# Two banded-attention layers as one program per engine, sequences one slot apart

## The chip, the cores and the metric

One Trainium2 chip; the kernel runs on all eight of its cores, two of the sixteen sequences on each. The cores don't exchange anything. The metric is the device time of the slowest core, in microseconds (us).

## What is computed

An input of 16 x 256 x 128 float32 (sequence, token, feature) goes through eight residual blocks, `x = x + block(layernorm(x))`: a hybrid of attention and a state-space scan, a stack of two windowed layers, causal attention, the same stack of two windowed layers again, causal attention with rotary positions, a mixture of experts, a random-feature attention, and the mixture again. The change touches only the stack of two windowed layers, which is computed twice with the same weights. One of its layers, cut to what matters (8 heads of 64, window 64):

```python
h = shift_token(x)                      # the second half of the features comes from the token before
q, k, v = split(h @ wqkv, 3)
q, k = l2norm(q) * qs, l2norm(k) * ksc
q, k = rotary_xpos(q, k)                # q * cos * scale + rotate_half(q) * sin * scale; k with 1 / scale
o = local_attention(q, k, v)            # token i sees tokens i-64 to i; softmax of 8 * q.k
x = x + o @ wo
h = shift_token(x)
h = (h - mean(h)) / sqrt(var(h) + 1e-5) * lg + lb
a, g = split(h @ w1 + b1, 2)            # hidden width 341
x = x + (a * gelu(g)) @ w2 + b2
```

## The kernel before

A core holds its 512 tokens feature by token: 128 partitions are the features, 256 columns are one sequence. X is the residual, Y the stack's own running sum, H the shifted copy of Y, Z a normed copy. Each stage is a block of its own with one instruction list per engine, and semaphores order the lists; at the end of a block all engines meet. Every engine works its list strictly in order, so what stands behind a waiting instruction waits too.

`l0_ffn` (L1682) is the stack: a norm of X into Y and H (`norm_stage`, L151), and then, for each of the two layers, `window_attention_stage` (L1249), `norm_stage` with weights into Z, and `gated_mlp_stage` (L927). All of these take both sequences together.

`window_attention_stage` works with four head pairs (`g`) per sequence; a pair of heads fills the 128 partitions, and 512 columns hold its queries and its keys. PE projects a pair (L1321). ACT copies even pairs out of PSUM (L1460) and squares them (L1461, L1464), DVE copies odd ones (L1539). PE sums the squares of each head and spreads the sum over its 64 rows in one product with a 128x128 matrix (L1329); DVE clips it (L1543), ACT turns it into an inverse norm with Ln and Exp (L1469, L1471). SyncE swaps the halves of each head by DMA (L1678), POOL multiplies the swapped copy by the sine table (L1637), DVE the straight one by the cosine table (L1549). Their sum is made by DVE for the first sequence (L1559) and by POOL for the second (L1643); DVE multiplies by the inverse norm (L1563), and POOL writes a bfloat16 copy ("low", L1648).

Then come eight rounds, one per sequence and head pair. In a round PE multiplies the low copies to get scores (`maxima`, L1354 to L1360), DVE reduces them to row maxima (L1570), PE transposes these (`turn`, L1368), ACT negates them into shifts (L1502); PE computes the true scores in float32 and adds the shifts and the band mask (`scores`, L1378 to L1391), ACT takes the exponential (L1479), PE multiplies by the values and by ones (`values`, L1407, L1411), ACT makes the reciprocal with Ln and Exp (L1492, L1494), DVE normalizes (L1576). The maxima and the value results have two sets of banks each, so that the maxima of round n + 2 and the scores of round n stand side by side in PE's list. After the last round PE mixes the heads (L1420) and DVE adds to H and Y (L1583, L1587).

The order inside each engine's list is written out by hand, at the end of each engine's function. PSUM has eight banks of 512 float32 columns, and which step may take a bank is settled by waits on the step that last read it. ACT holds one table of functions at a time: the norm loads the one with Gelu behind its last Exp, the network loads the other back (L115).

## Time and profile before

| | us |
|---|---|
| median of 3 runs (1011.51 to 1017.5) | 1015.78 |
| the profiled execution | 1016.92 |
| its span, on the slowest core | 1015.1 |
| spans of the eight cores | 1004.7 to 1015.1 |
| PE busy in the span | 782.1 |
| DVE busy | 557.8 |
| ACT busy | 508.5 |
| POOL busy | 295.6 |

A span goes from the first to the last instruction of a core. Busy time is the time in which an engine had an instruction under way. "PEclk" in the profile is the share of TensorE's full clock that was granted. An operation of the timeline that stands as "x4" is four instructions in a row; a float32 product is two instructions on PE, so x4 is two products. L-numbers are lines of the kernel before.

### The profile page before, as it was taken

What the parts mean: (1) busy time and instruction counts of PE and PEld (TensorE: products, weight loads), DVE (VectorE), ACT (ScalarE), POOL (GpSimd) and SP (SyncE); (2) the same over time, 40 slices, a digit from 0 to 9 for tenths busy, and PEclk for the clock granted to TensorE, in tenths of its full rate; (3) what the DMA queues carried; (4) which work ended last, traced back from release to release, by engine and by line L of the source; (5) the groups of instructions that cost most, each with busy time, mean ns of one, the idle gap of its engine ahead of it and who ended that gap; (6) DMA issues with size and microseconds to landing.
All of it is one profiled execution on the core that took longest, in us unless ns stands there. A gap on an engine that the chain in (4) does not pass through costs nothing. (4 is left out here: it accounts for less than half of the span.)

```text
span 1015.1 us, 15858 instructions; the slowest of 8 cores (1004.7 to 1015.1 us)
## 1 busy us (share of the span) xinstructions
PE 782.1 (77%) x5948; PEld 524.3 (52%) x5948; DVE 557.8 (55%) x885; ACT 508.5 (50%) x940; POOL 295.6 (29%) x217
## 2 busy tenths in 40 slices
PE   4777278877867887897688787887779799676997
PEld 2444145555546465465444455645554487433785
DVE  1771489999944944853442773683353344154334
ACT  3444377878834654553444554564345371233830
POOL 0375078887820630550010370270010000000000
PEclk8777658898889998897888999899798799798898
DMA  9400211111020200300000300200400020000200
GB/s 283 145 2 1 67 39 34 25 30 40 7 101 18 66 2 5 78 2 1 0 1 1 73 12 1 63 21 2 170 1 1 1 85 0 1 1 1 67 19 11
DMA packets 20236, 37.48 MB, mean 37 GB/s; under 512 B 3904, under 2 KB 15808, under 8 KB 19392
## 3 DMA queue, kind: packets, MB, share of 16 engines
q1 hardware_dynamic: 20160, 36.46, 12.3%
q8 instruction: 48, 0.79, 0.3%
q14 instruction: 28, 0.23, 0.1%
HBM read 25.37 MB, written 1.61 MB: 27 GB/s over the span
## 5 line engine op out<-in xcount | busy, mean ns | idle before, releaser
L2685 POOL TENSOR_TENSOR arena<-arena 128x1024 f32<-128x1024 f32 x56 | 130.7, 2353 | 62.6 <-ACT arena L2595 62.6
L2668 DVE TENSOR_TENSOR_SCAN arena<-banks,arena 128x1024 f32<-128x1024 f32 x64 | 142.1, 2274 | 8.6 <-ACT banks L2589 8.0
L1637 POOL TENSOR_TENSOR arena<-arena 128x512 f32<-128x512 f32 x32 | 51.3, 1603 | 113.9 <-DMA arena<-arena 113.8
L2589 ACT ACTIVATE banks<-banks 128x1020 f32<-128x1020 f32 x64 | 64.5, 1008 | 30.4 <-PE banks L2485 29.6
L2485 PE MATMUL banks<-arena 128*128 128x255 bf16 x256 | 47.7, 319 | 32.0 <-DVE arena L2668 30.6
L442 DVE TENSOR_REDUCE arena<-banks 128x4 f32<-128x1024 f32 (+1 forms) x48 | 49.8, 1046 | 38.1 <-PE banks L429 32.5
L1140 ACT ACTIVATE arena<-banks,arena 128x256 f32<-128x256 f32 x128 | 56.0, 473 | 25.7 <-PE banks L1099 25.5
L203 ACT ACTIVATE arena<-banks 128x256 f32<-128x256 f32 x30 | 11.5, 384 | 112.0 <-PE banks L184 111.5
L2595 ACT COPY arena<-banks 128x512 f32<-128x512 f32 x112 | 60.5, 598 | 11.9 <-PE banks L2503 11.8
L2503 PE MATMUL banks<-arena,w_ssm_scan 96*128 96x256 bf16 x256 | 47.5, 318 | 18.2 <-ACTq L2165 13.3
L1109 PE MATMUL banks<-arena 128*128 128x256 f32 x256 | 61.3, 397 | 0.0
L1099 PE MATMUL banks<-Z,arena 128*128 128x256 f32 x256 | 60.6, 395 | 0.0
L761 ACT ACTIVATE arena<-banks 128x1024 f32<-128x1024 f32 (+1 forms) x48 | 40.4, 879 | 33.8 <-PE banks L675 24.4
L1109 PEld LDWEIGHTS banks<-arena 128*128 128x128 f32 x256 | 50.7, 199 | 8.7 <-issue 1.3
L1099 PEld LDWEIGHTS banks<-Z,arena 128*128 128x128 f32 x256 | 50.8, 199 | 8.0 <-issue 0.6
L1196 DVE TENSOR_TENSOR arena<-arena 128x256 f32<-128x256 f32 x128 | 43.3, 420 | 19.3 <-DMA arena<-scratch_g 19.3
L493 PE MATMUL banks<-arena 128*128 128x256 bf16 x288 | 41.0, 305 | 14.2 <-DVE arena L548 14.2
L2485 PEld LDWEIGHTS banks<-arena 128*128 128x128 bf16 x256 | 22.7, 109 | 53.7 <-DVE arena L2668 46.8
L1648 POOL TENSOR_TENSOR arena<-arena,w_constants 128x512 bf16<-128x512 f32 x32 | 36.6, 1143 | 32.6 <-DVE arena L1563 32.6
L1321 PE MATMUL banks<-H,w_l_ffn 128*128 128x256 f32 x128 | 34.9, 428 | 10.5 <-PEq L176 6.6
L2503 PEld LDWEIGHTS banks<-arena,w_ssm_scan 96*128 96x128 bf16 x256 | 29.0, 114 | 26.5 <-DVE banks L2639 14.0
L493 PEld LDWEIGHTS banks<-arena 128*128 128x128 bf16 x288 | 30.8, 109 | 22.6 <-DVE arena L548 15.2
(313 smaller groups left out, 1655.0 us busy)
## 6 DMA issues: line engine op xcount, KB each, us to landing
arena<-arena SPq DMA_DIRECT2D x48, 128.0 KB, 2.3
arena<-in_l_ffn SPq DMA_DIRECT2D x1, 4197.0 KB, 15.9
arena<-scratch_g SPq DMA_DIRECT2D x16, 256.0 KB, 5.6
w_l_ffn<-in_l_ffn SPq DMA_DIRECT2D x1, 3863.5 KB, 32.4
arena<-in_term_picks SPq DMA_DIRECT2D x2, 1536.0 KB, 13.0
arena<-arena SPq DMA_DIRECT2D x32, 64.0 KB, 2.0
w_l_attn_a<-in_l_attn_a SPq DMA_DIRECT2D x1, 1573.5 KB, 12.8
w_ssm_scan<-in_ssm_scan SPq DMA_DIRECT2D x1, 1545.5 KB, 21.8
```

What stands on the lines that cost most here:

```text
L442: return dve.tensor_reduce(to, banks[:, :, :, 0:look_keys(n, causal)], AX_X, ALU.max)
L493: last = pe.matmul(bank(s, b, n)[:, h * SEQ:(h + 1) * SEQ], sel[s][:, 2 * n + h, part, :], low[s][b][part], start=(part == 0), stop=(part ...
L1099: pe.matmul(hbank[f], w1[:, e, f * 128:(f + 1) * 128], z[:, cols(i, u)], start=True, stop=True)\
L1109: last = pe.matmul(obank[u], w2[:, e, f, :], hid[u, e][:, f, :], start=False, stop=(e == EXPERTS - 1 and f == 3))
L1140: act.activation(hid[u, e][:, f, :], hbank[f], ACT.Relu, bias=b1[:, e, f:f + 1])\
L1637: pool.tensor_tensor(half[b][:, g, :], half[b][:, g, :], sin_w, ALU.mult).then_inc(sides[b].sem, 1)
L2485: last = pe.matmul(decay_bank[n % 2][:, i // 2, i % 2 * SEQ + 1:i % 2 * SEQ + SEQ], selected[dg][:, d * 128:d * 128 + 128], DS[par][:, d / ...
L2503: last = pe.matmul(ring(t, n, half)[:, i * SEQ:i * SEQ + SEQ], pick[0:96, d * 128:d * 128 + 128], US[par][0:96, :], start=True, stop=True)
L2589: act.activation(bank, bank, ACT.Exp).then_inc(decayed.sem, 1)
L2595: act.copy(buffer_of(t, n)[:, half * 512:half * 512 + 512], ring(t, n, half)).then_inc(copied.sem, 1)
L2668: dve.tensor_tensor_scan(own(n), line(decay_bank[n % 2]), own(n), 0.0, ALU.mult, ALU.add)\
L2685: pool.tensor_tensor(four(h[par][:, m * 1024:m * 1024 + 1024]), four(buffer_of(t, n)), Bs[par].unsqueeze(1).to_broadcast([128, 4, SEQ]), A ...
```

## The change

`l0_ffn`, its two attention stages, its norms and its networks become one block, `windows_stage`. A slot is one layer of one sequence; the slots run in the order (layer 0, sequence 0), (0, 1), (1, 0), (1, 1), and the four rounds of a slot follow those of the slot before. While a slot's rounds run, each engine's list holds between them the tail of the past slot (mixing, sum, norm, network, sum) and the head of the next (projections, squares, inverse norms, rotation).

In a slot's loop the tail stands first, beside the slot's rounds 0 to 2; the next heads' projections begin behind round 3's maxima, and the last two rounds stand between the steps of their chain. There is one pair of banks for maxima and one bank for value results in place of two each; maxima of round n + 1 wait for the shifts of round n, and values of round n for the normalization of round n - 1. Three banks are handed round among all other products in the order of a list (`uses`), each waiting for the last read of the use three places before.

The sums of squares are made with a 128x32 matrix into 32 rows of one shared bank per pair, so that one clip, one Ln and one Exp serve all four pairs (four of each before); a new product with a 32-row matrix spreads the inverse norms over 128 rows again, and DVE reads them from PSUM. DVE now squares the odd pairs itself, right behind its copy, makes the rotation's sum of pair 0 and the low copy of pair 0; POOL makes the other sums and low copies. The buffer of squares is shared by the two sequences. Both layers' cosine and sine tables are kept. The table of Gelu is loaded and the other loaded back once per slot, eight loads per stage in place of four.

```diff
 TINY_SCALE = 2.0 ** 20
 
 
-def window_attention_stage(k, name, src, y, w, tables, shifted):
+def windows_stage(k, name, w):
...
+    together = ((0,), (1,), (2, 3))
...
+    sq = [pairs(take(4 * BANK), 4)] * BATCH
...
+    score_bank, max_bank, value_bank = k.psum[:, 2:4, :], k.psum[:, 4:6, :], k.psum[:, 6, :]
+    turn_bank = max_bank[:, :, 320:448]
+    free_banks = (0, 1, 7)
+    uses = [("enter", 0, b) for b in seqs]
+    uses += [("g", (0, 1), 0), ("bc", (0, 0), 0), ("bc", (0, 0), 1), ("g", (0, 1), 1), ("g", (0, 1), 2), ("g", (0, 1), 3),
+             ("bc", (0, 0), 2), ("bc", (0, 0), 3), ("v", (0, 0), 0), ("v", (0, 0), 1), ("ss", (0, 1), 0),
+             ("bc", (0, 1), 0), ("bc", (0, 1), 1)]
+    for n, own in enumerate(slots[1:]):
+        past, after = slots[n], slots[n + 2] if n < 2 else None
+        uses += [("bc", own, 2), ("bc", own, 3), ("mix", past, 0), ("v", own, 0), ("v", own, 1), ("norm", past, 0)]
+        uses += [("m", past, p) for p in range(3)] + [("out", past, 0)]
+        if after:
+            uses += [("g", after, g) for g in groups] + [("ss", after, 0), ("bc", after, 0), ("bc", after, 1)]
+    uses += [("mix", slots[3], 0), ("norm", slots[3], 0)] + [("m", slots[3], p) for p in range(3)] + [("out", slots[3], 0)]
+    place = {use: n for n, use in enumerate(uses)}
+    assert len(place) == len(uses)
+    first_heads = {("g", (0, 0), g): 2 + g for g in groups} | {("ss", (0, 0), 0): 6}
+
+    def bank(*use):
+        return k.psum[:, first_heads[use] if use in first_heads else free_banks[place[use] % 3], :]
...
+    def last_read(use):
+
+        what, at, n = use
+        if what == "enter":
+            return entered["dve"].sem, entered["dve"].at(f"y{n}")
+        source, step = {"g": (rotated, f"sq{n}") if n % 2 else (squares, f"sq{n}"), "ss": (rotated, "clip"),
+                        "bc": (rotated, f"qk{n}"), "v": (values_kept, "v"), "mix": (added, "own"), "norm": (added, "z"),
+                        "m": (added, f"hid{n}"), "out": (added, "sum")}[what]
+        return source[at].sem, source[at].at(step)
...
+            def sum_squares(at):
+
+                to = bank("ss", at, 0) if at == (0, 0) else freed("ss", at, 0)
+                pe.wait_ge(squares[at].sem, squares[at].at("sq2"))
+                pe.wait_ge(rotated[at].sem, rotated[at].at("sq3"))
+                for g in groups:
+                    last = pe.matmul(to[rows(g), :], head_sum, sq[at[1]][:, g, :], start=True, stop=True)
+                last.then_inc(projected[at].sem, 1)
+
+            def broadcast(at, pair):
+
+                to = [freed("bc", at, g) for g in pair]
+                pe.wait_ge(squares[at].sem, squares[at].at("exp"))
+                for g, own in zip(pair, to):
+                    pe.matmul(own, spread[rows(g), :], root[at[1]][rows(g), :], start=True, stop=True)\
+                        .then_inc(projected[at].sem, 1)
...
+            first, second = slots[0], slots[1]
             for g in groups:
-                project(0, g)
-            for pair in ((0, 1), (2, 3)):
-                for g in pair:
-                    sum_squares(0, g)
-                for g in pair:
-                    project(1, g)
+                project(first, g)
+            project(second, 0)
+            sum_squares(first)
+            broadcast(first, (0, 1))
+            project(second, 1)
+            project(second, 2)
             maxima(0)
-            sum_squares(1, 0)
-            sum_squares(1, 1)
+            project(second, 3)
             turn(0)
-            for n in rounds:
+
+            scores(0)
+            maxima(1)
+            broadcast(first, (2, 3))
+            project_values(first)
+            turn(1)
...
+            for s in (1, 2, 3):
+                n, own, past = 4 * s, slots[s], slots[s - 1]
                 scores(n)
-                if n == 0:
-                    maxima(1)
-                    sum_squares(1, 2)
-                    sum_squares(1, 3)
-                if n < BATCH:
-                    project_values(n)
-                if n + 1 < len(rounds):
-                    turn(n + 1)
-                if n + 2 < len(rounds):
-                    maxima(n + 2)
-                if n:
-                    values(n - 1)
-            mix(0)
-            values(rounds[-1])
-            mix(1)
+                maxima(n + 1)
+                broadcast(own, (2, 3))
+                mix(past)
+                project_values(own)
+                center(past)
+                turn(n + 1)
+                scores(n + 1)
+                variance(past)
+                maxima(n + 2)
+                values(n)
+                turn(n + 2)
+                for part in range(3):
+                    hidden(past, part)
+                scores(n + 2)
+                output(past)
+                maxima(n + 3)
+                values(n + 1)
+                turn(n + 3)
+                if s < 3:
+                    after = slots[s + 1]
+                    for g in groups:
+                        project(after, g)
+                scores(n + 3)
+                if s < 3:
+                    sum_squares(after)
+                values(n + 2)
+                if s < 3:
+                    broadcast(after, (0, 1))
+                values(n + 3)
+                if s < 3:
+                    maxima(n + 4)
+                    turn(n + 4)
+            mix(slots[3])
+            center(slots[3])
+            variance(slots[3])
+            for part in range(3):
+                hidden(slots[3], part)
+            output(slots[3])
...
+            for s in (1, 2, 3):
+                n, own, past = 4 * s, slots[s], slots[s - 1]
                 exponential(n)
-                if n == 0:
-                    root(1, 0)
-                if n < BATCH:
-                    keep_values(n)
-                if n + 1 < len(rounds):
-                    shifts(n + 1)
-                if n:
-                    reciprocal(n - 1)
-                if n < 3:
-                    root(1, n + 1)
-            reciprocal(rounds[-1])
+                square(past)
+                shifts(n + 1)
+                keep_values(own)
+                deviation(past)
+                exponential(n + 1)
+                reciprocal(n)
+                shifts(n + 2)
+                gates(past)
+                exponential(n + 2)
+                shifts(n + 3)
+                if s < 3:
+                    after = slots[s + 1]
+                    copy_square(after, 0)
+                    reciprocal(n + 1)
+                    copy_square(after, 1)
+                else:
+                    reciprocal(n + 1)
+                exponential(n + 3)
+                if s < 3:
+                    inverse_norms(after)
+                reciprocal(n + 2)
+                reciprocal(n + 3)
+                if s < 3:
+                    shifts(n + 4)
+            square(slots[3])
+            deviation(slots[3])
+            gates(slots[3])
...
+            def unit_vectors(at, g):
+                b = at[1]
+                if g:
+                    dve.wait_ge(sides[at].sem, sides[at].at(f"add{g}"))
+                else:
+                    dve.wait_ge(rotated[at].sem, rotated[at].at("add0"))
+                dve.wait_ge(projected[at].sem, projected[at].at(f"bc{g}"))
+                if g == 0:
+                    dve.tensor_tensor(qkb_flat[b][:, 0:BANK], raw[b][:, 0, :], bank("bc", at, 0), ALU.mult)\
+                        .then_inc(rotated[at].sem, 1)
+                    dve.wait_ge(rotated[at].sem, rotated[at].at("low0"))
+                dve.tensor_tensor(raw[b][:, g, :], raw[b][:, g, :], bank("bc", at, g), ALU.mult)\
+                    .then_inc(rotated[at].sem, 1)
 
             def reduce(n):
...
+            copy_raw(first, 1)
+            copy_raw(first, 3)
+            cosine(first, 0)
+            clip(first)
+            rotate_first(first)
+            unit_vectors(first, 0)
+            cosine(first, 1)
+            unit_vectors(first, 1)
             reduce(0)
+            copy_raw(second, 1)
+            cosine(first, 2)
+            cosine(first, 3)
             reduce(1)
+            unit_vectors(first, 2)
+            unit_vectors(first, 3)
+            copy_raw(second, 3)
+            weigh_tables(1)
+            reduce(2)
+            cosine(second, 0)
+            clip(second)
+            rotate_first(second)
+            normalize(0)
...
+            for s in (1, 2, 3):
+                n, own, past = 4 * s, slots[s], slots[s - 1]
+                reduce(n + 1)
+                unit_vectors(own, 2)
+                unit_vectors(own, 3)
+                add(past)
+                reduce(n + 2)
+                norm_out(past)
+                normalize(n)
+                gated(past)
+                sum_out(past)
+                reduce(n + 3)
+                if s < 3:
+                    after = slots[s + 1]
+                    copy_raw(after, 1)
+                    normalize(n + 1)
+                    copy_raw(after, 3)
+                    cosine(after, 0)
+                    clip(after)
+                    rotate_first(after)
+                    normalize(n + 2)
+                    unit_vectors(after, 0)
+                    cosine(after, 1)
+                    unit_vectors(after, 1)
+                    reduce(n + 4)
+                    normalize(n + 3)
+                    cosine(after, 2)
+                    cosine(after, 3)
...
+            for at in slots:
+                pool.wait_ge(cleared.sem, cleared.at(11 if at[0] else 7))
+                sine(at, 0)
+                sine(at, 1)
+                add(at, 1)
+                low(at, 1)
+                sine(at, 2)
+                add(at, 2)
+                sine(at, 3)
+                add(at, 3)
+                low(at, 2)
+                low(at, 3)
...
-    g["head_sum"] = (feature[:, None] // 64 == feature[None, :] // 64).astype(f)
+    g["head_sum"] = (feature[:, None] // 64 == np.arange(32)[None, :] % 2).astype(f)
+    g["head_spread"] = (feature[:, None] % 32 == feature[None, :] // 64).astype(f)
...
-        l0_ffn(k, f"ffn{n}", weights.get("l0_ffn"))
+        windows_stage(k, f"ffn{n}", weights.get("l0_ffn"))
```

## Rows read from the trace of the kernel before

**Rows 1.** The page, its first line.
```profile
span 1015.1 us, 15858 instructions; the slowest of 8 cores (1004.7 to 1015.1 us)
```

**Rows 2.** Stretches: us, busy PE, PEld, DVE, ACT, POOL (instructions), PEclk, DMA share, GB/s.
```profile
322.10:384.10 62.00, 52.29 (x376) 34.01 (x376) 41.04 (x68) 33.66 (x64) 27.03 (x20) 0.94 0.15 35
384.10:390.20 6.10, 3.61 (x8) 2.06 (x8) 1.65 (x4) 3.76 (x7) 0.00 (x0) 0.72 0.00 0
316.40:482.10 165.70, 135.08 (x848) 89.33 (x848) 98.47 (x172) 85.51 (x162) 55.01 (x41) 0.90 0.11 26
559.30:719.00 159.70, 128.41 (x848) 85.44 (x848) 98.39 (x172) 85.25 (x162) 54.57 (x41) 0.95 0.12 27
```

**Rows 3.** Timeline of the first stack's start: start us, us, engine, line, operation [idle before].
```profile
319.81 0.85 DVE L232 TENSOR_TENSOR H<-banks,arena 64x256 f32<-64x256 f32 x2
...
322.19 5.38 PE L1321 MATMUL banks<-H,w_l_ffn 128*128 128x256 f32 x16 [3.29 <-PEq L176]
...
323.62 0.59 ACT L1460 COPY arena<-banks 128x512 f32<-128x512 f32 x1 [3.38 <-PE banks L1321]
...
324.11 0.60 ACT L1461 ACTIVATE arena<-banks 128x512 f32<-128x512 f32 x1
...
328.25 1.27 POOL L1637 TENSOR_TENSOR arena<-arena 128x512 f32<-128x512 f32 x1 [11.71 <-DMA arena<-arena]
...
339.81 0.44 PE L1368 MATMUL banks<-w_constants,arena 128*128 128x128 f32 x2 [1.29 <-DVE arena L1570]
```

**Rows 4.** Timeline: products back to back, and one round in the steady state.
```profile
329.12 1.89 PE L1321 MATMUL banks<-H,w_l_ffn 128*128 128x256 f32 x8
...
330.85 1.88 PE L1329 MATMUL banks<-arena,w_l_ffn 128*128 128x512 f32 x4
...
365.55 0.47 ACT L1502 ACTIVATE arena<-banks,w_constants 128x256 bf16<-128x256 f32 x1
...
365.69 0.76 PE L1407 MATMUL banks<-arena 128*64 128x192 f32 x8
...
365.79 0.89 DVE L1570 TENSOR_REDUCE arena<-banks 128x2 f32<-128x256 f32 x2 [0.80 <-PE banks L1360]
...
366.92 0.60 PE L1378 MATMUL banks<-arena 64*128 64x192 f32 x4
...
367.04 0.38 ACT L1492 ACTIVATE arena<-banks 128x256 f32<-128x256 f32 x1 [1.02 <-PE banks L1411]
...
367.45 0.42 ACT L1494 ACTIVATE arena<-arena 128x256 f32<-128x256 f32 x1
...
369.03 0.76 PE L1407 MATMUL banks<-arena 128*64 128x192 f32 x8
```

**Rows 5.** Timeline of PE in another stage, line 690 and what follows.
```profile
76.08 1.07 PE L690 MATMUL banks<-arena 128*32 128x256 f32 x16
77.08 0.39 PE L659 MATMUL banks<-arena 64*128 64x256 bf16 x3
```

**Rows 6.** Lines L1549 and L1576: duration ns min/median/max, first to last start.
```profile
L1549 DVE TENSOR_TENSOR arena<-arena x32: 675/1145/1755, 329.9 to 676.1; 128x512 f32<-128x512 f32 x32
...
L1576 DVE TENSOR_TENSOR arena<-banks,arena x32: 410/425/426, 357.2 to 700.1; 128x256 f32<-128x256 f32 x32
```

**Rows 7.** Groups by line, 316 to 482.5: xcount, busy us, mean ns, idle before.
```profile
L1637 POOL TENSOR_TENSOR arena<-arena 128x512 f32<-128x512 f32 x16 | 25.9, 1618 | 57.0 <-DMA arena<-arena 56.9
...
L1471 ACT ACTIVATE arena<-arena,w_l_ffn 128x512 f32<-128x512 f32 x16 | 11.6, 722 | 0.5
...
L1469 ACT ACTIVATE arena<-arena 128x512 f32<-128x512 f32 x16 | 9.9, 622 | 2.5 <-DVE arena L1543 2.5
...
L997 DVE SCALAR_TENSOR_TENSOR arena<-banks,w_l_ffn,arena 128x256 f32<-128x256 f32 x8 | 3.9, 484 | 7.8 <-PE banks L962 5.7 <-ACT arena L982 2.0
...
L982 ACT ACTIVATE arena<-banks,w_l_ffn 128x256 f32<-128x256 f32 x8 | 3.8, 473 | 7.2 <-PE banks L960 7.2
...
L115 ACT ACT_TABLE_LOAD x4 | 5.1, 1283 | 0.1
```

More of the change, by code:

```diff
@@ L1449, in _ @@
-            mix(0)
-            values(rounds[-1])
-            mix(1)
+            scores(0)
[3 more added lines that the diff above has]
+            turn(1)
+            sum_squares(second)
+            scores(1)
+            maxima(2)
+            values(0)
+            turn(2)
+            broadcast(second, (0, 1))
+            scores(2)
+            maxima(3)
+            values(1)
+            turn(3)
+            scores(3)
+            values(2)
@@ new lines, in _ @@
+            for what in ("sq", "ln", "exp"):
+                for b in seqs:
+                    enter(what, b)
+            first, second = slots[0], slots[1]
+            copy_square(first, 0)
+            copy_square(first, 1)
+            copy_square(second, 0)
+            inverse_norms(first)
+            copy_square(second, 1)
+            shifts(0)
+            exponential(0)
+            keep_values(first)
+            shifts(1)
+            exponential(1)
+            inverse_norms(second)
@@ L1625, in _ @@
-            add(0)
-            normalize(rounds[-1])
-            add(1)
-            dve.wait_ge(added.sem, added.at(f"own{BATCH - 1}"))
+            unit_vectors(first, 2)
[7 more added lines that the diff above has]
+            normalize(0)
+            unit_vectors(second, 0)
+            cosine(second, 1)
+            reduce(3)
@@ new lines, in _ @@
+            normalize(1)
+            unit_vectors(second, 1)
+            cosine(second, 2)
+            cosine(second, 3)
+            normalize(2)
+            reduce(4)
+            normalize(3)
+            for s in (1, 2, 3):
[26 more added lines that the diff above has]
+                    cosine(after, 3)
+                else:
+                    normalize(n + 1)
+                    normalize(n + 2)
+                    normalize(n + 3)
```

537 lines of the change are left out of this document (314 added, 223 removed).

## The prediction

> **What bounds the kernel now.** The page first: the span is 1015.1 us [rows 1], the profiled execution 1016.92, so 1.8 us lie around the span. Eight stages share it, so I went to the view of stretches and cut it at the stages that the change rewrites [rows 2]. The windowed layers run twice, 316.4 to 482.1 and 559.3 to 719.0: 165.7 and 159.7 us, 162.7 in the mean, 325.4 together. Nothing else is touched. The two runs of this one program differ by 6.0 us: 0.90 of the clock was granted in the first and 0.95 in the second, on levels of 1.2 and 2.4 GHz. In an attention part of 62 us PE is busy 52 and POOL 27; in the norm behind it POOL does nothing, DVE and PE little. Then the order of time inside a layer [rows 3]: from the first projection (322.19) to the first turned maxima (339.81) 17.6 us pass, a chain over ACT, the swap DMAs (copied out at 324.21, sine at 328.25: 4.0 us), POOL and DVE. Once it runs, a round repeats every 3.34 us (365.69 to 369.03) with PE going from one product to the next [rows 4]. So a layer is bound by PE for some 14 us, by chains for the rest.
>
> **PE's work after, per slot (one layer of one sequence).** Four float32 products of 256 columns take 1.73 us before the next line starts (329.12 to 330.85), 0.43 each; two of 512 columns 1.88 with a tail of 0.16, 0.86 each [rows 4]. A slot has 8 projections 3.45, values 1.72, four rounds 13.4, mixing 1.73, centre and variance 0.86, hidden 2.6, output 1.3. The four sums of squares were 3.4; each now has 32 output columns and its own quarter of a bank's rows. Line 690, with 128x32 weights, did eight 256-column products in 1.00 us, which one after another would take 3.45 [rows 5]. So I take 0.87; the other end is 3.4. New are four spreads from 32 rows to 128 columns, 512 columns each. No row has that shape; line 1378's pair on 64 rows each took 0.60 with its tail for 192 columns, where one product alone is 0.32 plus 0.16 [rows 4]. So a pair costs 0.86 to 1.72, and I take 0.86, since it goes to two banks like line 1378's. Sum 27.6 us a slot, 110 a stage: if nothing waited, a third of the stage would go.
>
> **What waits.** Each engine runs one list in order, so I followed the longest chain through a steady slot (the third; t = 0 where PE starts the scores of its round 0). Prices are from [rows 3, 4, 6, 7], 0.03 to 0.06 us from engine to engine, 0.2 from a last product's start to its reader.
> - POOL holds the start: low copy of pair 1 (from -1.2) 1.0, sine 1.6, 0.3 until DVE's cosine, add 1.6, sine 1.3, add 1.3: till 6.0. DVE: unit vectors 0.69, the two shifted sums of the past slot 0.85: 7.7. The second value projection and the centring wait for these; PE's own work up to there ends at 5.4.
> - Centre 0.43, ACT's square 0.38 (PE's turn beside it) and shifts 0.47: 9.3. Rest of the scores 0.52, variance 0.43, maxima 0.62, values 1.23: 12.2.
> - ACT: reciprocal 0.83, shifts 0.47, table load 1.28, three gates 1.45: 16.4. DVE's gate 0.48, PE's three output products, begun at 16.6 behind the scores, seen at 18.1. DVE's three sums 1.45, row maxima 0.89, turn 0.31: 20.9.
> - Four projections 3.45, copy and square of the last on DVE 1.4: 26.1. Sums 0.87: 27.1. DVE's cosine, held by the swap (landed 26.4) and slowed by POOL's sine, ends at 28.1; clip 0.69, Ln 0.62, Exp 0.72: 30.2. Reciprocal 0.83, normalize 0.42, two products of 0.69: 33.0. Cosine 0.68, POOL's add 1.3, unit vectors 0.69, row maxima 0.89, turn 0.31: 37.0.
>
> So a steady slot takes 37 us for 27.6 of PE. The norm and the network are moved beside the rounds, but not hidden: from 7.7 to 20.9 they are links of the chain, since DVE's next row maxima and ACT's next shifts are queued behind them. In the second slot POOL is 3.7 us further on, which leaves 1.0 less: 36.
>
> First slot, with the entry: norm to H 4.4 (316.4 to 320.7); projections 5.3, one half-clock stretch in them as now; copies and squares till 11.3; sums, clip, Ln, Exp, spread till 15.8; two products 1.4, cosine 0.7, add 1.3, unit vectors 0.7, row maxima and turn 1.3: 21.2; scores till 22.5. Then PE stands from 24.0 to 29.6: the value projection needs the bank of the second sequence's last projection, which DVE squares only behind the first's last unit vectors, and these wait for five POOL operations. Values 1.9, kept 1.2, turn, shifts and scores 1.4, maxima and row maxima 1.6: 35.7. Cosine, clip, Ln, Exp 3.0, spread and scores 2.0, two rounds 3.9: 44.6. Unit vectors, two cosines beside POOL, normalize 4.0, values and turn: 50.
>
> Last slot with the drain: as the steady one to its last turn (20.1, as layer 1 adds once), rounds out 5.9, then in line mix 1.9, sum 1.0, centre, square, variance 2.0, Ln to Z 1.8, hidden 2.8, gate to end 2.1: 37.6.
>
> Sum 50 + 36 + 37 + 37.6 = 160.6. Off: neighbours on one engine start about 0.1 before the one ahead ends (323.62 + 0.59 against 324.11 [rows 3]), five on the chain of a slot: -2. On: the clock. Behind the present drain 0.72 was granted [rows 2]; after the change PE stands 5.6 us in the first slot and 3.3 before each slot's last turn. That costs nothing where PE next waits for POOL anyway, and 6.5 a stage (1.5 in the first slot, 0.7 in each other, the rest in the drain) where it doesn't: I take 2. So 160.6 a stage, 2.1 less than 162.7, 4.2 in all: 1012.7 for the profiled execution. That lay 1.1 above the median of the runs shown, 1015.78: **1012 us**.
>
> Costed at nothing: weighing the second layer's tables (1.4 us of DVE) in the first slot's wait, 1.4 once if that goes; the loads back to the exponential's table, as PE reaches the scores behind them 6 us later, 1.28 a slot if not; SP's swaps, 12 a slot at 0.6, 7.4 of 37 us, no slot's behind another's.
>
> A rule of the Trainium skill on the cosine. A DVE product of two SBUF operands took 0.68 to 1.75 us, half of them over 1.14, as POOL ran; one with a PSUM operand 0.41 to 0.43 always [rows 6]. "SBUF — State Buffer", section "Who interferes with whom", says that of two such instructions the second waits out the first. The trace agrees in kind; by the rule the cosine issued beside the sine ends 0.3 later in each slot, some 1 us a stage, and the sum would be 1014.
>
> **Rivals.**
> - Faster: the links overlap more than my series, above all POOL's line. Its operations take 1.27 alone [rows 3] and 1.62 in the mean [rows 7]; the unit vectors now read PSUM and may leave POOL alone, and then the values, sums and centring move up. At 47, 33, 34 and 36 a stage is 150 us, 25 less in all: 991. For it: PE has only 27.6 us of work a slot. Against: each link is a wait or a queue in the program.
> - Slower: the clock. PE's place is the start of each slot, behind the idle 3.3 us, and the drain. If these run at 1.2 GHz, mixing and projections double on the chain: 3 us in each of three slots, 2 in the fill, 2 in the drain, 13; less the 2 counted and 3 that POOL's line hides, 8 a stage: 1028. It decides once a stage is granted under 0.88. For it: 0.72 behind today's drain [rows 2]. "TensorE: Matmul & The Clock Gate" in the Trainium skill, section "What's actually happening", calls the low level the default, which activity lifts. Against: today's runs wait as often, and were granted 0.90 and 0.95 [rows 2].
> - The change doesn't do what it says: sums and spreads run one after another. 2.6 a slot on the sums, 0.8 on the spreads, 13 a stage: 1038. Line 690 speaks against it [rows 5].
>
> **Chances.** The forecast, with its own range of 1003 to 1021: 0.42; faster rival 0.28; slower 0.26; the last 0.04. Half a per cent is about what a measurement can tell from no change here; around the median its bounds are 1010.7 and 1020.9. Of the forecast's chance 0.14 lies under them, 0.25 between, 0.03 over; of the slower rival's 0.04 lies between. Faster 0.14 + 0.28 = 0.42; same 0.25 + 0.04 = 0.29; slower 0.03 + 0.22 + 0.04 = 0.29. The range leaves out the far ends of both rivals: 986 to 1032.
>
> **What would show it.** In the profile after: 36 to 38 us between the output sums of successive slots; 50 us from the entry to the scores of round 4; PE idle 5 to 6 us ahead of the first value projection and some 3 ahead of each slot's last turn, released there by DVE's row maxima; POOL's add as what DVE's unit vectors wait for; four sums in 0.9 us; a granted clock of 0.90 to 0.95 in the stage. I am wrong if a slot takes under 35 or over 39 us, and my chain is wrong if PE's long waits stand elsewhere.

## The result: slower by about 1.2 per cent

The changed kernel took 1026.6 us in the median of six runs (1023.6 to 1028.6). Against the kernel before, run beside it, that is a ratio of 1.0117, with a 95% interval of 1.009 to 1.0145: slower, where 1012 us was forecast, with "faster" as the likeliest outcome (0.42). On the chips used later some cores were granted no more than 0.81 of the clock through much of a stage (core 6 of `fill_first`: 179.3 us at 0.78), so stage lengths below leave such executions out, and beside the ratio, which is of the slowest core and still holds some of them, stands the median span over all cores of the same runs.

The time went into the stage that the change rewrites. Stretches of the profile after, slowest core, cut at the first scores of rounds 4, 8 and 12 (that is, at the slots), then both executions of the stage whole, which answer to [rows 2]. Columns: stretch, its length, the busy time of each engine with instructions, granted clock, DMA share, GB/s:

```profile
core 7: us, PE busy (x) PEld busy (x) DVE busy (x) ACT busy (x) POOL busy (x), PEclk, DMA share, GB/s
317.80:372.80 55.00, 41.92 (x232) 23.49 (x232) 31.47 (x57) 17.44 (x35) 20.71 (x17) 0.78 0.16 39
372.80:408.20 35.40, 29.90 (x221) 19.17 (x220) 19.29 (x38) 17.37 (x34) 10.38 (x10) 0.99 0.13 30
408.20:447.20 39.00, 33.68 (x219) 21.25 (x218) 20.44 (x39) 16.92 (x32) 12.82 (x11) 0.88 0.12 28
447.20:489.20 42.00, 35.48 (x213) 22.79 (x212) 16.49 (x34) 18.85 (x34) 7.72 (x6) 0.88 0.00 1
317.80:489.20 171.40, 140.99 (x880) 86.69 (x880) 87.67 (x166) 70.58 (x134) 51.63 (x41) 0.87 0.11 25
568.30:734.90 166.60, 136.45 (x880) 83.95 (x880) 87.85 (x166) 70.64 (x134) 51.43 (x41) 0.90 0.11 26
```

171.4 and 166.6 stand against 165.7 and 159.7: 12.6 us more in the two, and the span grew from 1015.1 to 1025.5. DVE's busy time fell from 98.4 to 87.7 us and ACT's from 85.4 to 70.6, but neither was the bound. The granted clock is the column that went the wrong way, from 0.90 and 0.95 to 0.87 and 0.90. Where it was at 1.2 GHz (0.50) in the first execution, with what PE did there (two more stretches, of 3.4 us each, stand at the entry and in the drain):

```profile
332.10:338.90 6.80, 6.62 (x19) 3.53 (x20) 2.66 (x4) 0.83 (x3) 2.31 (x3) 0.50 0.38 91
345.80:352.60 6.80, 4.28 (x10) 1.79 (x14) 5.10 (x7) 0.46 (x1) 4.91 (x5) 0.50 0.34 80
359.40:366.20 6.80, 6.80 (x39) 3.42 (x37) 3.29 (x6) 1.38 (x3) 1.26 (x1) 0.50 0.00 0
407.20:417.40 10.20, 9.86 (x35) 5.71 (x36) 5.17 (x9) 1.18 (x2) 8.46 (x7) 0.50 0.01 2
448.20:455.00 6.80, 6.80 (x20) 3.40 (x20) 3.46 (x5) 0.70 (x1) 6.64 (x6) 0.50 0.00 0
```

Each stands behind or at the end of a wait of PE, and in four of the five PE is busy nearly throughout: the low clock falls on work, not on idle time. The same in the timeline (start, busy time, engine, line, operation; in brackets the idle time before it and who ended it), first the first slot, then the end of the second slot and the start of the third:

```profile
328.90 1.07 PE L1400 MATMUL banks<-arena,w_l_ffn 128*32 128x512 f32 x8 [0.74 <-DVE arena L1767]
332.28 2.08 PE L1408 MATMUL banks<-arena,w_l_ffn 32*128 32x512 f32 x4 [2.31 <-ACT arena L1632]
342.32 1.13 PE L1408 MATMUL banks<-arena,w_l_ffn 32*128 32x512 f32 x4
348.32 3.78 PE L1414 MATMUL banks<-w_l_ffn,H 128*128 128x512 f32 x4 [4.87 <-DVE arena L1767]
359.14 1.84 PE L1408 MATMUL banks<-arena,w_l_ffn 32*128 32x512 f32 x4 [2.08 <-ACT arena L1632]
...
398.24 0.69 DVE L1778 TENSOR_TENSOR arena<-arena 128x512 f32<-128x512 f32 x1 [0.42 <-DMA arena<-arena]
398.35 1.72 POOL L1950 TENSOR_TENSOR arena<-arena 128x512 f32<-128x512 f32 x1 [19.27 <-DMA arena<-arena]
406.00 0.69 DVE L1798 TENSOR_TENSOR arena<-arena,banks 128x512 f32<-128x512 f32 x1 [1.44 <-POOL arena L1956]
406.60 0.88 DVE L1806 TENSOR_REDUCE arena<-banks 128x2 f32<-128x256 f32 x2
407.54 0.69 PE L1443 MATMUL banks<-w_constants,arena 128*128 128x128 f32 x2 [3.08 <-DVE arena L1806]
407.73 2.36 DVE L1778 TENSOR_TENSOR arena<-arena 128x512 f32<-128x512 f32 x2
411.47 2.08 PE L1408 MATMUL banks<-arena,w_l_ffn 32*128 32x512 f32 x4
```

A pair of spreads (L1408) takes 1.13 at full clock (342.32) and 2.08 at half (332.28, 411.47); the two value projections (L1414) 3.78 behind a wait of 4.87, and 1.88 elsewhere. The waits of 2.31, 4.87, 2.08 and 3.08 us are the places to remember. They don't force the low clock each time: core 3 below has the same waits, and no low stretch behind those of 2.08 and 3.08 that are shown here.

**One trace, sixteen executions.** The stage runs twice on each of eight cores, always the same program, and the clock differs. I cut all sixteen into slots. The best one, its first slot and then the whole, to set against the rows above:

```profile
320.30:368.80 48.50, 35.14 (x234) 20.36 (x234) 31.64 (x57) 17.48 (x35) 20.64 (x17) 0.93 0.18 44
320.30:480.40 160.10, 128.44 (x880) 80.35 (x880) 87.65 (x166) 70.55 (x134) 51.46 (x41) 0.96 0.11 27
```

That is core 3: 160.1 us at 0.96, beside 171.4 at 0.87. Over the sixteen the stage takes 166.4 us in the mean with 33.5 at 1.2 GHz, and a straight line through them gives 0.38 us for each us at 1.2 GHz. The kernel before has 161.5 us in the mean with 22.6 at 1.2 GHz, and 0.32. Carried on to no low clock, both lines end near 154 (153.7 and 154.3). That is a fit, not a run; the changed kernel with its waits filled, below, stands at 156.6 with 1.00 granted. The kernel before comes near that clock in the second execution of its core 1:

```profile
555.70:712.15 156.45, 124.10 (x848) 82.59 (x848) 99.19 (x172) 85.27 (x162) 54.73 (x41) 0.98 0.12 28
```

So at a like clock the new order is no shorter than the old one; the best execution above, 160.1 at 0.96, against the old one's 159.7 at 0.95 [rows 2] says the same. Of the 4.9 us between the two means, an estimate from the fit puts 4.1 (10.9 us more at 1.2 GHz, 0.38 each) down to the time at 1.2 GHz that the new order adds.

### The profile page after: what moved, and what is told of

It is laid out like the page before. It is cut to its first block and busy times, and to the rows that moved or that the text cites. A ratio compares the mean times of both kernels' runs of the same rounds, so it can differ in the third digit from the quotient of the medians.

```text
span 1025.5 us, 15838 instructions; the slowest of 8 cores (1014.5 to 1025.5 us)
## 1 busy us (share of the span) xinstructions
PE 793.9 (77%) x6012; PEld 521.3 (51%) x6012; DVE 535.7 (52%) x873; ACT 479.4 (47%) x884; POOL 288.6 (28%) x217
## 5 line engine op out<-in xcount | busy, mean ns | idle before, releaser
L1950 POOL TENSOR_TENSOR arena<-arena 128x512 f32<-128x512 f32 x32 | 46.2, 1447 | 104.3 <-DMA arena<-arena 104.3
L1109 PE MATMUL banks<-arena 128*128 128x256 f32 x256 | 58.0, 381 | 0.0
L1109 PEld LDWEIGHTS banks<-arena 128*128 128x128 f32 x256 | 48.3, 190 | 7.7 <-issue 1.3
L493 PE MATMUL banks<-arena 128*128 128x256 bf16 x288 | 39.6, 298 | 14.2 <-DVE arena L548 14.2
L1806 DVE TENSOR_REDUCE arena<-banks 128x2 f32<-128x256 f32 x64 | 28.4, 486 | 39.4 <-PE banks L1435 39.1
L1956 POOL TENSOR_TENSOR arena<-arena 128x512 f32<-128x512 f32 x24 | 32.3, 1345 | 45.7 <-DVE arena L1778 44.6
L2800 PEld LDWEIGHTS banks<-arena,w_ssm_scan 96*128 96x128 bf16 x256 | 29.3, 115 | 26.1 <-DVE banks L2936 14.0
L203 ACT ACTIVATE arena<-banks 128x256 f32<-128x256 f32 x18 | 6.9, 384 | 71.8 <-PE banks L184 71.5
```

Source lines behind the costliest of these rows:

```text
L493: last = pe.matmul(bank(s, b, n)[:, h * SEQ:(h + 1) * SEQ], sel[s][:, 2 * n + h, part, :], low[s][b][part], start=(part == 0), stop=(part ...
L1109: last = pe.matmul(obank[u], w2[:, e, f, :], hid[u, e][:, f, :], start=False, stop=(e == EXPERTS - 1 and f == 3))
L1950: pool.tensor_tensor(half[b][:, g, :], half[b][:, g, :], sin_w[layer], ALU.mult).then_inc(sides[at].sem, 1)
L2800: last = pe.matmul(ring(t, n, half)[:, i * SEQ:i * SEQ + SEQ], pick[0:96, d * 128:d * 128 + 128], US[par][0:96, :], start=True, stop=True)
```

## The experiments

Two theories. **Clock**: the links are about as long as forecast, and the low clock behind PE's waits costs some 10 us a stage, not 2. **Chain**: the links themselves are longer than summed, and the clock stands beside them. Means below are over the executions of a run that are kept: the stage, its four slots, and the time at 1.2 GHz. The last column is the median span over all cores of the runs behind the ratio, this kernel's and that of the kernel before beside it (for the first row, of its one profiled execution).

| run | stage | slots | low clock | ratio to before (95%) | median core, before |
|---|---|---|---|---|---|
| changed kernel | 166.4 | 52.1 + 35.3 + 37.2 + 41.8 | 33.5 | 1.0117 (1.009 to 1.0145) | 1020.0, 1008.4 |
| after_again | 166.6 | 52.2 + 35.3 + 37.5 + 41.6 | 32.9 | 1.0059 (1.001 to 1.0107) | 1020.5, 1010.0 |
| fill_all | 157.2 | 46.7 + 35.0 + 36.2 + 39.3 | 1.5 | 0.9944 (0.9888 to 1.0) | 1003.3, 1008.5 |
| fill_all_again | 157.3 | 46.8 + 35.0 + 36.2 + 39.4 | 2.0 | 0.9804 (0.9773 to 0.9835) | 1000.0, 1010.0 |
| fill_first | 160.9 | 46.7 + 35.2 + 37.3 + 41.7 | 16.2 | 1.009 (1.0043 to 1.0137) | 1012.1, 1008.5 |
| fill_late | 163.0 | 53.1 + 35.0 + 36.2 + 38.8 | 19.8 | 1.0033 (0.9998 to 1.0068) | 1013.2, 1008.3 |
| square | 163.5 | 47.6 + 35.3 + 38.7 + 41.9 | 31.9 | 1.0087 (1.0034 to 1.0139) | 1015.6, 1008.5 |
| red | 165.3 | 52.6 + 33.2 + 36.4 + 43.2 | 29.3 | 1.0106 (1.0026 to 1.0186) | 1020.2, 1008.5 |
| pool_order | 161.2 | 47.6 + 33.6 + 36.8 + 43.2 | 26.4 | 1.0069 (1.0011 to 1.0128) | 1014.2, 1007.8 |
| pool_fill | 154.3 | 45.6 + 33.8 + 35.4 + 39.6 | 5.6 | 1.0024 (0.9973 to 1.0075) | 1002.2, 1007.8 |
| pool_fill2 | 154.9 | 46.7 + 33.6 + 35.7 + 39.0 | 4.1 | 0.9899 (0.9846 to 0.9951) | 996.3, 1008.3 |
| wide_sums | 176.7 | 55.9 + 37.8 + 41.2 + 41.8 | 32.4 | 1.0364 (1.0244 to 1.0485) | 1043.2, 1007.8 |
| before_fill | 163.4 | | 19.8 | 0.9897 (0.9841 to 0.9953) | 1009.7, 1010.0 |

**Fill PE's waits.** `warm` writes products of a constant matrix and X into a bank that is free at that point; nobody reads them. There are 4, 10 and 4 in the first slot, 2 and 6 in each of the next two, 2 and 4 in the drain, 40 a stage; two of these places:

```diff
+            def warm(to, products):
+                for _ in range(products):
+                    pe.matmul(to[:, 0:SEQ], k.c["center"], k.X[:, tok(0, SEQ)], start=True, stop=True)
...
             broadcast(first, (2, 3))
+            warm(value_bank, 10)
             project_values(first)
...
                     maxima(n + 4)
+                    warm(bank("bc", after, 2), 6)
                     turn(n + 4)
```

> Products whose result nobody reads are put on TensorE into its waits, after the changed kernel's own order, each wait filled but for about half a us. Theory one, the clock: in the changed kernel's stages 34 us of the mean 166.7 run at 1.2 GHz, and over the sixteen executions in its trace a slot is 0.43 us longer for each us of that. With the waits filled under 15 us remain at 1.2 GHz, each stage is 8 or more shorter, and the time is 1010 or less. Theory two, the chain: the links are long by themselves and the low clock stands beside them. Then the filling saves nothing, and where it overruns a wait it costs: 1026 to 1034.

Stretches of the filled kernel, one execution by slots, then two whole:

```profile
553.10:599.80 46.70, 40.51 (x269) 25.31 (x269) 31.65 (x57) 17.45 (x35) 20.67 (x17) 1.00 0.19 46
599.80:634.82 35.02, 33.16 (x235) 21.90 (x234) 18.98 (x38) 17.33 (x34) 10.05 (x10) 1.00 0.13 31
634.82:671.03 36.21, 33.54 (x236) 21.79 (x235) 20.70 (x39) 16.94 (x32) 13.11 (x11) 1.00 0.13 30
671.03:709.70 38.67, 33.80 (x225) 22.40 (x224) 16.29 (x34) 18.83 (x34) 7.71 (x6) 1.00 0.00 1
317.30:474.00 156.70, 141.00 (x960) 91.41 (x960) 87.75 (x166) 70.50 (x134) 51.54 (x41) 1.00 0.12 28
553.10:709.70 156.60, 141.00 (x960) 91.41 (x960) 87.62 (x166) 70.56 (x134) 51.53 (x41) 1.00 0.12 28
```

960 matrix instructions in place of 880, and 156.6 us in place of 166 to 171. The granted clock is 1.00, DVE, ACT and POOL do what they did. The ten products in the longest wait end before what PE waits for:

```profile
574.48 1.13 PE L1409 MATMUL banks<-arena,w_l_ffn 32*128 32x512 f32 x4
575.54 4.58 PE L1530 MATMUL banks<-X,w_constants_norm 128*128 128x256 f32 x20
580.55 1.98 PE L1415 MATMUL banks<-w_l_ffn,H 128*128 128x512 f32 x4 [0.43 <-DVE arena L1776]
```

The value projections start no earlier against the spread ahead of them (6.07 us behind its start, 6.00 before), but take 1.98 and not 3.78. The clock theory holds for the stage; the chain theory, by which filling saves nothing, falls. The time does not show it as clearly: 1017.7 us in the median of all runs and 1004.8 at best, where 1010 or less was expected, and the interval of the ratio touches 1. The median core went from 1020.0 to 1003.3. So the run was made again beside the changed kernel as it is.

> The changed kernel as it is, on the chip and in the hour of the other runs. Stages of 164 to 171 us with 0.87 to 0.91 of the clock granted, and 1.009 to 1.015 of the kernel before, as at first; if its stages came out at 157 here, the filled kernels would have gained by the chip and not by their products.

> The changed kernel with its waits filled once more, beside the changed kernel itself. The clock: stages of 156 to 158 us at 0.98 or more, 9 us under the changed kernel's in the same call, and a time about 18 us under it. The chain: no difference between the two beyond 3 us.

On this chip the filled kernel ran at 1005.9 us (1004.5 to 1007.2), the changed one at 1026.1 at the least, with stages of 157.3 against 166.6. Nine us a stage make 18 of these 20, and the median core shows 20.5 (1020.5 and 1000.0). The changed kernel's ratio, 1.0059, was lower than the 1.009 to 1.015 expected; its stages came as expected. The kernel before had slower slowest cores here than beside the other runs (1025.1 in the median of the runs behind the ratio, 1014.6 to 1017.4 there), which lowers every ratio made on this chip; by the median core the changed kernel is at 1.010 and the filled one at 0.990, not 0.980.

**One half at a time.** The same products in the first slot only (`fill_first`), then in all but the first slot (`fill_late`).

> The same unread products, but only in the first slot of a stage: ahead of the two spreads and in the 4.9 us before the first value projection. The clock: the first slot has 17.3 us at 1.2 GHz in the mean and would have 7 or less, so 53.4 becomes about 48, and two stages make 1016. The slots behind it keep their low clock, 36 to 39 and 42 us. The chain: the first slot stays at 52 to 55, and the time at 1026 to 1028.

> The other half of the filling: the changed kernel with unread products in the waits of the second to fourth slots and of the drain only (2 and 6 a slot, 2 and 4 in the drain), the first slot as it is. The clock, priced slot by slot: the first slot stays at 48 to 55 with its 10 to 24 us at 1.2 GHz; the third goes to 36.2 and the last to 38.7 to 40.1, 4 to 6 a stage together, 1016 to 1020. Rival, one cause for all: if the low clock of the late slots were an after-effect of the first slot's, they would stay at 36 to 39 and 42, and the time at 1026.

```profile
313.80:360.50 46.70, 40.56 (x270) 25.34 (x270) 31.67 (x57) 17.51 (x35) 20.70 (x17) 1.00 0.20 46
313.80:473.70 159.90, 136.49 (x916) 86.89 (x916) 87.86 (x166) 70.56 (x134) 51.51 (x41) 0.96 0.12 27
```

That is the first kernel, core 0: its first slot takes 46.7 at 1.00, its later ones keep 37.3 and 41.7 (table). The second mirrors it: 53.1, then 36.2 and 38.8. Of the 166.4 the first slot's filling took 5.5 and the late one's 3.4, and the two together 9.2: they add up, and each slot's loss comes from its own waits. The late slots' low clock is no after-effect of the first slot's. `fill_late` gained less than the 4 to 6 expected: its own slots gave 4.3 (0.3, 1.0 and 3.0), but the unfilled first slot took 1.0 more. The ratio of `fill_first`, 1.009 where 1016 us was expected, goes by the slowest core and does not follow its stages; the median core went from 1020.0 to 1012.1, 7.9 of the 11 that two stages make.

**Take the wait away instead.** `square`: DVE copies and squares the second sequence's last projection ahead of the first sequence's last unit vectors.

```diff
+            copy_raw(second, 3)
             unit_vectors(first, 2)
             unit_vectors(first, 3)
-            copy_raw(second, 3)
```

> The one DVE pair that holds TensorE in the first slot (copy and square of the second sequence's last projection) goes ahead of the first sequence's last two unit vectors. The wait of 4.9 us before the first value projection shrinks to under 1. By the chain alone the values, the second turn and all behind them come about 3 earlier a stage: 1020. By the clock as well, since the stretch at 1.2 GHz that follows this wait (6.8 us, in which the values took 3.6 and not 1.7) goes too: 5 to 7 a stage, 1012 to 1016. If the first sequence's last unit vectors, now later by 1.4, were what the slot hangs on: no change, 1026.

The wait ahead of the values went from 4.87 to 1.26 us, and the first slot from 52.1 to 47.6, nearly what filling gave. But the third slot grew from 37.2 to 38.7: the low stretches there became longer, and of 4.5 us 2.9 were left. Expected were 5 to 7. Here a shorter wait at one place came with a longer low stretch at another: 17.3 us at 1.2 GHz went to 11.7 in the first slot, 5.2 to 8.5 in the third.

`red`: DVE reduces the next row maxima ahead of the second unit vectors.

```diff
                     unit_vectors(after, 0)
                     cosine(after, 1)
+                    reduce(n + 4)
                     unit_vectors(after, 1)
-                    reduce(n + 4)
```

> The row maxima of the next head pair go ahead of the second unit vectors on DVE, in the second to fourth slots alike: the last turn no longer waits for POOL's add, and TensorE's wait there goes from 3.1 to about 1.1 us. By the chain alone nothing follows, since POOL's line of six operations behind it sets when the last two pairs are ready: 1026. By the clock the low stretch behind this wait shrinks in the slots that have it (9 and 10 us of the third and the fourth): 3 to 6 a stage, 1014 to 1020.

Neither expectation came out. The stage gained 1.1, not 3 to 6, with 4.2 us less at 1.2 GHz; the second slot is 2 us shorter, and the last takes 1.4 more though it has less time at 1.2 GHz (7.4 us against 10.0). That is near the chain's "nothing follows".

**Shorten POOL's line, then fill.** `pool_order` takes in `square` and `red`, DVE makes pair 1's sum, and POOL's list becomes (`pool_fill` and `pool_fill2` add products to this):

```diff
-                sine(at, 0)
-                sine(at, 1)
-                add(at, 1)
-                low(at, 1)
-                sine(at, 2)
...
+                for g in groups:
+                    sine(at, g)
+                low(at, 1)
+                add(at, 2)
+                add(at, 3)
                 low(at, 2)
```

> No product is added. POOL's line per slot is put in another order and one link shorter: its four sines first, the second pair's sum goes to DVE, then low copy, the last two sums and the low copies; on DVE the row maxima of the next slot's round 0 go ahead of the second unit vectors, and the square that held the first slot ahead of its last unit vectors. The chain: at full clock POOL's last sum came 5.9 us into a steady slot and would come 3 earlier, so centring moves from 7.9 to about 5; three slots give 3 each, the first 4, a stage of 166.7 in the mean becomes about 153 to 156 though part of it still runs at 1.2 GHz, and the time is 1000 to 1006. Rival, the shared port: four sines in a row run beside DVE's cosines and sums, each DVE product on two SBUF operands takes up to 1 longer, the gain of a slot goes to 1 or less, and the time is 1016 or more.

> The order of the run before this one, with unread products in the waits that are left: 4, 4 and 3 ahead of the first slot's spreads and values, 1 and 2 in each later slot, 2 and 4 in the drain. The clock: the stage is granted 0.97 or more and is 145 to 149 us, 7 or more under the order alone; time 985 to 995. The chain alone: the same as the order without the products, or up to 3 longer.

```profile
424.22 2.94 POOL L1962 TENSOR_TENSOR arena<-arena 128x512 f32<-128x512 f32 x2 [1.51 <-DMA arena<-arena]
424.49 1.55 DVE L1787 TENSOR_TENSOR arena<-arena 128x512 f32<-128x512 f32 x1
```

In these rows of the filled one, the third and fourth sine wait 1.51 for SyncE's swap, and the second cosine takes 1.55 beside them, where it took 0.68 at 403.87 of the changed kernel. At full clock the steady slots take 33.8 and 34.8, not 35.0 and 36.2: a gain of 1.2 to 1.4 where 3 was expected. The swap, which had not landed, and DVE beside POOL are where I see the rest go; no run separates them. So the order alone missed its 153 to 156 a stage (161.2) and its 1000 to 1006 (ratio 1.007), and filled it missed 145 to 149 and 985 to 995 (154.3; 1.002): its best stages took 151 us, but others kept low stretches, 5.6 us in the mean. My guess was that too few products stood in the shorter waits, so more of them were put back:

> The shortest order found with its waits filled more fully: POOL's sines first, the second pair's sum on DVE, the two row maxima and the square moved ahead, and 3 products at the entry, 4, 6 and 3 in the first slot, 2 and 4 in each later one, 2 and 4 in the drain. By the clock every stage is granted 0.98 or more and is 152 to 155 us: the shorter waits of this order had left stretches of 3 to 7 us at 1.2 GHz. Time 994 to 1002, below the kernel before by 1.5 per cent and below the filled order of the change by 0.5. If the entry's products delay the first projection: 0.6 a stage of it is lost.

```profile
319.60:471.80 152.20, 137.26 (x948) 89.46 (x948) 93.39 (x170) 70.55 (x134) 47.56 (x37) 1.00 0.12 29
549.50:704.60 155.10, 138.37 (x948) 90.71 (x948) 94.63 (x170) 70.60 (x134) 47.86 (x37) 0.99 0.12 28
```

The mean stage lies in the expected range, but single ones took 152.1 to 158.0 at 0.97 to 1.00, and the mean of 154.9 is no shorter than the 154.3 of `pool_fill`: the added products took 1.5 us of low clock away and gained nothing in the stage. The time was 1009.5 in the median and 1000.7 at best, a ratio of 0.990, not the 0.985 or less expected. By the median core both filled orders beat both kernels: the filled change at 0.995 and 0.990 of the kernel before, this one at 0.988. Which of the two is better these runs don't settle: by stage and median core this one, by the lowest ratio the other.

**Take back the narrow sums.** Each of the four now writes the whole bank with a 128x128 matrix of ones.

> The changed kernel with its four sums of squares per slot made with 128 output columns each, one after another into the whole bank, so that their results are not the reference's. This takes back the narrow, side-by-side sums alone: 3.4 us where they take 0.9 (from one start to the next line's). By the chain 2.5 more in each of four slots, 8 to 10 a stage, 1042 to 1046. By the clock some of it is given back, since TensorE is busier ahead of the spread: 1030 to 1038. Under 1030 the sums would not be on the chain at all.

```profile
325.50 3.67 PE L1400 MATMUL banks<-arena,w_constants 128*128 128x512 f32 x8 [0.74 <-DVE arena L1767]
```

3.67 against 1.07 for the narrow four. The stage is 10.3 longer, and the last slot, which has no sums, is unchanged. The sums are a link of the chain (8 to 10 was expected). The time, 1056.4 in the median, was over the 1042 to 1046 expected; the median core went from 1020.0 to 1043.2, and twice 10.3 explains 21 of these 23.

**The same products in the kernel before**, in the norms of its windowed layers.

> The kernel before, its order unchanged, with unread products in its waits at the norms of the windowed layers: 2 and 7 in the first norm, 3 and 5 in the norm of each layer, 4 behind the first layer's network. The clock as a price that both kernels pay: over its sixteen executions this stage of the kernel before is 161.5 us with 22.6 at 1.2 GHz, and 0.32 longer for each us of that. The products stand ahead of about half of these stretches: 12 us or less remain, the stage is 157 to 159, the time 1006 to 1011. Rival: the price is one of the new order alone, and the products do nothing or cost 1 to 3 a stage: 1016 to 1022.

```profile
318.70:481.00 162.30, 140.30 (x906) 96.26 (x906) 99.12 (x172) 85.26 (x162) 54.17 (x41) 0.95 0.11 27
558.80:723.50 164.70, 143.03 (x906) 98.33 (x906) 99.12 (x172) 85.39 (x162) 54.94 (x41) 0.93 0.11 27
```

No: the stage was 163.4 in the mean with 19.8 at 1.2 GHz, where 157 to 159 with 12 or less was expected. 1.9 us more were spent and most of the low clock stayed, as the rival had it in its cost, 1 to 3 a stage. The ratio, 0.990, is better than 1 all the same, but it was made on the chip where the kernel before had slower slowest cores: by the median core the two are the same, 1009.7 and 1010.0. As the low stretches stayed, this run does not tell whether the old order pays the same price; what it takes at full clock was not measured.

## Why the prediction was wrong

**What failed: the term for the clock.** The prediction put 2 us a stage, and 0 to 6.5 as bounds. Measured, not filled against filled: 166.4 less 157.2 is 9.2 in the means, and 166.4 less 156.6 is 9.8 against the execution at 1.00; both are outside its own bounds. By slots of that execution, expected at most against measured: first 1.5 and 5.4 (52.1 less 46.7); second 0.7 and 0.3; third 0.7 and 1.0; last with drain 3.6 and 3.1 (41.8 less 38.7). The miss is the first slot. I counted one low stretch there behind the longest wait; there are up to three, behind 2.31, 4.87 and 2.08 us, and the work under them is on the chain: spreads, projections, values, scores. And the reason for taking 2 of the 6.5, that PE next waits for POOL anyway, was a weak one: the third slot in the first rows, at 0.88, takes 39.0 against 36.2 at 1.00.

The price stood in the prediction's own first paragraph. The same program took 165.7 us at 0.90 and 159.7 at 0.95 [rows 2], 6.0 us for 0.05 of the clock; a forecast of 0.90 to 0.95 for the new stage, with the links priced at full clock and 2 us for the rest, does not go with that. And the gain of 2.1 was counted against 162.7, which has the old order's own low clock in it; at 0.98 that order took 156.45.

**What held: the chain.** Rows of the filled kernel, third slot, whose round 0 starts at 634.82:

```profile
640.65 2.04 POOL L1970 TENSOR_TENSOR arena<-arena,w_constants 128x512 bf16<-128x512 f32 x2
642.70 0.70 PE L1504 MATMUL banks<-H,w_constants_norm 128*128 128x256 f32 x2
649.77 1.40 ACT L1691 ACTIVATE arena<-banks,w_l_ffn 128x256 f32<-128x256 f32 x3
653.26 0.98 DVE L1863 SCALAR_TENSOR_TENSOR H<-banks,w_l_ffn,Y 64x256 f32<-64x256 f32 x2 [1.58 <-PE banks L1524]
661.11 1.07 PE L1400 MATMUL banks<-arena,w_l_ffn 128*32 128x512 f32 x8 [0.34 <-DVE arena L1776]
670.66 0.44 PE L1444 MATMUL banks<-w_constants,arena 128*128 128x128 f32 x2 [0.47 <-DVE arena L1815]
671.03 0.59 PE L1455 MATMUL banks<-arena 64*128 64x192 f32 x4
```

From 634.82: POOL's sums done at 5.8 (6.0 forecast), centring at 7.9 (7.7), gates done at 16.4 (16.4), the output seen at 18.4 (18.1), sums begun at 26.3 (26.1), the next slot at 36.2 (37.0). First slot 46.7 (50), second 35.0 (36), last 38.7 (37.6). 156.6 against 158.6 before the clock's term. Most of that is the first slot, whose first value projection starts at 27.5 (29.6). The two errors have opposite signs: 7.8 too little for the clock, 2.0 too much for the chain, 5.8 a stage in all (166.4 against 160.6). That the total was missed by no more is luck.

**Point by point.** PE idle 5 to 6 us ahead of the first value projection: 4.87, just under; some 3 ahead of the last turn, released by the row maxima: 3.08, DVE L1806. POOL's add releases the unit vectors: 1.44, L1956. Four sums in 0.9: 1.07 with the last one's tail. 36 to 38 us between output sums: 39.3 (390.12 to 429.44), over the bound I had named as the sign of being wrong. 50 us from the entry to round 4: 55.0. A clock of 0.90 to 0.95: 0.87 and 0.90.

One cover was misjudged without a price. The load back to the exponential's table was costed at nothing, as PE would reach the scores behind it 6 us later; it reaches them at once:

```profile
388.05 1.28 ACT L115 ACT_TABLE_LOAD   x1
...
388.34 0.45 PE L1467 MATMUL banks<-w_l_ffn,w_constants_bf 128*128 128x320 bf16 x2
...
389.34 0.70 ACT L1639 ACTIVATE arena<-banks 128x640 f32<-128x640 f32 x1
```

The exponential starts when the load ends, 0.5 behind the scores (388.79). The chain runs through the output products and DVE's sums meanwhile, and so the slot does not show it.

**The rivals.** The slower one, "the clock", is what happened: 168.6 and 1028 against 169.0 (the slowest core's two in the mean) and 1026.6; its point of decision, under 0.88, lies between the two executions. Its working fits less well than its total: it had 3 in each later slot and 2 in the fill, where the filled kernel shows 0.3, 1.0 and 3.1 in the later slots, drain included, and 5.4 in the first. So the close total is in part luck. What stood against it, that the old stage waits as often and was granted 0.90 and 0.95 [rows 2], did not carry over: 22.6 us at 1.2 GHz became 33.5. "TensorE: Matmul & The Clock Gate" in the Trainium skill, section "What's actually happening", had been cited for it: the low level is the default and activity lifts it. The filled kernels agree, at 1.00 with nothing changed but activity. The faster one wanted 150 at today's clock; even at full clock this order takes 156.6. That sums and spreads run one after another is excluded by 1.07 us for four sums and 1.13 for a pair of spreads.

**The rule on the cosine.** "SBUF — State Buffer" in the Trainium skill, section "Who interferes with whom": the second to issue waits out the first. In the changed kernel DVE's cosine at 398.24 took 0.69, and POOL's sine, issued 0.11 later, 1.72 where alone it takes 1.26: 0.46 more, with 0.58 of the cosine left. The trace agrees in kind. At this place POOL paid, so my 0.3 on the cosine was on the wrong engine. Where two cosines stand in a row beside a sine (407.73) DVE paid too: 2.36 in place of 1.28.

## What to carry to other kernels

Price the clock by slots and not as a remark: list the waits of PE that a new order makes (here those of 2.08 to 4.87 us), ask what dense work stands behind each, and take that work at half speed where it is on the chain. One trace of eight cores is already an experiment on this, as the same program runs under different clocks; compare old and new at a like clock before calling a chain shorter. And compare the median core as well as the slowest one. A few unread products in PE's waits tell in one run what the clock costs; here they took 9.2 us off a stage and the median core from 1.010 to 0.990 of the kernel before on one chip, while moving a single wait gave back 2.9 or 1.1 us.

## What was not expected of the hardware

That 80 more matrix instructions make a stage 9 to 10 us shorter: 156.6 us at 1.00 of the clock against 166.4 in the mean. And that two executions of one program on one chip differ by 11 us (160.1 and 171.4) with every other engine's busy time the same to 0.2 us.
